# Keys, masks and context in block order, four move buffers and a new order of work in a four-stage attention kernel on one core

## The chip, the cores and the metric

The kernel runs on one core of a Trainium2 chip. The metric is the device time of one execution in microseconds, as the median of the runs; three runs of the kernel before gave 2930.28, 2932.72 and 2938.72 us. A profiled execution of the same program gives the trace that the rows below are read from. A core has TensorE (PE, with its weight loads as PEld), VectorE (DVE), ScalarE (ACT), GpSimd (POOL), and SyncE (SP), which here only issues DMAs. Everything is computed in float32.

## The reference

Four blocks follow one another. L0 and L3 are a cross-attention of the 128 query tokens of each of 16 batches over 120 context tokens, with one head; L1 is a cross-attention with its softmax over the tokens and a layer norm. Both are short. L2 is a decoder of six layers, and the change is in it alone:

```python
def step(t, p):
    tn = _ln(t, norm_g, norm_b)
    t = _mha(tn, tn, skv, sq, sow, sob, tgt_mask) + t      # self-attention, 128 keys
    tn = _ln(t, norm_g, norm_b)
    t = _mha(src, tn, ckv, cq, cow, cob, src_mask) + t     # cross-attention, 120 keys
    tn = _ln(t, pg, pb)
    t = t + (jax.nn.relu(tn @ w1 + b1) @ w2 + b2)          # feed-forward, 512 wide
    return (t, None)

def _mha(s, t, kv_w, q_w, o_w, o_b, mask):
    ...
    scores = jnp.einsum('bhqd,bhkd->bhqk', q, k) * D ** (-0.5)
    scores = jnp.where(mask[:, None] == 0, jnp.float32(-1000000000.0), scores)
    attn = jax.nn.softmax(scores, axis=-1)
    o = jnp.einsum('bhqk,bhkd->bhqd', attn, v)
    ...
```

Here t is 16 x 128 x 128, there are 16 heads of 64, and the context is 16 x 120 x 64. The result of a softmax does not depend on the order in which the keys stand, as long as scores, mask and values agree on it.

## The kernel before

`front` computes L0 and L1 (and combines the cross-attention's weights), `decoder` computes L2, `l3` the last block. The decoder handles 96 items, one for each batch of each layer, layer by layer. It is a software pipeline written out by hand: `body(n, at)` holds, for each engine, one fixed order of steps, each for an item n + k with k from -4 to 2, and this body is run for every n, in a hardware loop in the middle and unrolled at the ends (on SP also around each change of layer, where the weights of the next layer are loaded). One pass of the body is called a period below. What sets the order is only the sequence of these calls, engine by engine, and the semaphore waits in them.

An item's 16 heads are worked in four groups (g = 0 to 3) of four heads. For self-attention (`sa_`) and for cross-attention (`ca_`, `c_`) a group goes through these steps:

- PE `sa_scores`, `ca_scores` (line 1147): queries times keys, a score tile of 128 queries by 128 or 120 keys a head, in PSUM.
- DVE `masks` (line 1587): adds the mask and finds the row's minimum (the scores are negated).
- ACT `exps` (line 1355): exponentials, with the row sum.
- DVE `sa_over`, `ca_over` (lines 1607, 1611): reciprocal of the sums; POOL `sa_norm`, `ca_norm` (lines 1468, 1473): the scaling of the 128 x 512 (128 x 480) probabilities.
- DVE `turn_blocks` (line 1616): turns 32 x 32 blocks of the probabilities into `blocks`, reading every fourth key for each of the four blocks.
- SP `sa_move`, `ca_move` (lines 997, 1003): four DMAs that bring the blocks of 32 queries each together, from 32 (cross-attention: 30) partitions to 128 (120), into `pT`, which holds the probabilities with the keys on the partitions.
- PE `sa_outputs`, `ca_outputs` (lines 1171, 1181): probabilities times values; ACT or DVE copies the result out of PSUM.

There are two buffers each of `probs`, `blocks` and `pT` (`g % 2`), so a turning waits until the move two groups earlier has landed and a move waits until the outputs two groups earlier are done. All issues of moves stand in one queue, SP's. PSUM has eight banks: two each for the scores, one each for the outputs of the two attentions (with the transposes of the norms in them, `turn`, line 1097), and two (`pj`) that the projections, the values, the two out-projections and the feed-forward share. A step that writes to a bank first waits for the copy out of the bank's previous user (`free`, with the cyclic lists `s_users` to `pj_users`).

Around the attentions: `project_T` (line 1112) makes queries and keys of the turned and scaled norm (`sa_affine`, line 1335), copies by ACT or DVE (lines 1330, 1542) bring them to SBUF; `out_projection` (line 1187) and `add_out` (line 1645) end each attention; `stats`, `rstd` on POOL (lines 1442, 1444), `centre` (line 1571) and `turn` are the norm; `feed_up`, `relu_up` (lines 1209, 1637) and `feed_down` (line 1218) the feed-forward.

## Time and profile before

| | us |
|---|---|
| median of three runs (lowest, highest) | 2932.72 (2930.28, 2938.72) |
| the profiled execution | 2927.74 |
| its span, first to last instruction | 2925.8 |
| PE busy | 2522.2 (86%) |
| DVE busy | 2224.6 (76%) |
| ACT busy | 1853.2 (63%) |
| POOL busy | 1225.8 (42%) |

Busy time is the time in which an engine has an instruction under way. SP does not stand in the table: it only issues DMAs, and what its queue holds is read from its own timeline. The mean granted clock of TensorE over the span is 0.944 of its higher level. "Idle before" and a bracketed time in a timeline are the time in which an engine had nothing to do before the row, with what ended the wait.

### The profile page before, as it was taken

What the parts mean: (1) busy time and instruction counts of PE and PEld (TensorE: products, weight loads), DVE (VectorE), ACT (ScalarE), POOL (GpSimd) and SP (SyncE); (2) the same over time, 40 slices, a digit from 0 to 9 for tenths busy, and PEclk for the clock granted to TensorE, in tenths of its full rate; (3) what the DMA queues carried; (4) which work ended last, traced back from release to release, by engine and by line L of the source; (5) the groups of instructions that cost most, each with busy time, mean ns of one, the idle gap of its engine ahead of it and who ended that gap; (6) DMA issues with size and microseconds to landing.
All of it is one profiled execution on the core that took longest, in us unless ns stands there. A gap on an engine that the chain in (4) does not pass through costs nothing. (4 is left out here: it accounts for less than half of the span.)

```text
span 2925.8 us, 80454 instructions
## 1 busy us (share of the span) xinstructions
PE 2522.2 (86%) x21328; PEld 1990.3 (68%) x21328; DVE 2224.6 (76%) x9882; ACT 1853.2 (63%) x7641; POOL 1225.8 (42%) x2058
## 2 busy tenths in 40 slices
PE   7689889888888989888888888889888888888877
PEld 6567667676676767667676766767676676666655
DVE  3578888778877778788777887777787777878764
ACT  2376676666766666676666766666676666666642
POOL 1344444344444434444444444444344444444431
PEclk9899999899999989999989999999999989999986
DMA  6523333333223333222333232333222333332320
GB/s 151 121 71 74 75 75 74 104 83 77 73 70 78 96 90 75 73 72 73 94 89 82 73 76 72 89 87 86 72 72 73 78 97 86 76 75 69 76 62 26
DMA packets 486940, 235.08 MB, mean 80 GB/s; under 512 B 68093, under 2 KB 478821, under 8 KB 486885
## 3 DMA queue, kind: packets, MB, share of 16 engines
q1 hardware_dynamic: 486804, 233.98, 32.2%
q10 hardware_dynamic: 80, 0.49, 0.1%
q8 instruction: 19, 0.31, 0.0%
q14 instruction: 37, 0.30, 0.0%
HBM read 31.89 MB, written 1.05 MB: 11 GB/s over the span
## 5 line engine op out<-in xcount | busy, mean ns | idle before, releaser
L1468 POOL TENSOR_TENSOR L_probs<-L_probs,L_part 128x512 f32<-128x512 f32 x384 | 399.3, 1040 | 592.5 <-DVE L_part L1607 592.5
L1355 ACT ACTIVATE L_probs<-L_masked,L_least 128x128 f32<-128x128 f32 x1536 | 594.9, 390 | 49.7 <-DVE L_blocks L1616 45.9
L1355 ACT ACTIVATE L_c_probs<-L_c_masked,L_c_least 128x120 f32<-128x120 f32 x1536 | 582.2, 383 | 4.1 <-DVE L_c_blocks L1616 4.1
L1616 DVE STREAM_TRANSPOSE L_blocks<-L_probs 128x512 f32<-128x512 f32 x384 | 425.5, 1108 | 163.9 <-DMA L_pT<-L_blocks 159.4
L1473 POOL TENSOR_TENSOR L_c_probs<-L_c_probs,L_c_part 128x480 f32<-128x480 f32 x384 | 378.8, 986 | 232.8 <-DVE L_c_part L1611 226.8
L1587 DVE CUSTOM_DVE_ANT_0 L_c_masked<-bank,L_ca_mask_now 128x120 f32<-128x120 f32 x1536 | 342.2, 279 | 146.8 <-PE bank L1147 70.2
L1171 PE MATMUL bank<-L_pT,L_v 128*64 128x128 f32 x3072 | 266.7, 298 | 202.6 <-DMA L_pT<-L_blocks 202.4
L1616 DVE STREAM_TRANSPOSE L_c_blocks<-L_c_probs 128x512 f32<-128x512 f32 x384 | 426.1, 1110 | 1.0 <-DMA L_c_pT<-L_c_blocks 0.8
L1587 DVE CUSTOM_DVE_ANT_0 L_masked<-bank,L_sa_mask_now 128x128 f32<-128x128 f32 x1536 | 348.9, 282 | 36.6 <-PE bank L1147 36.4
L1171 PEld LDWEIGHTS bank<-L_pT,L_v 128*64 128x64 f32 x3072 | 181.7, 145 | 284.9 <-DMA L_pT<-L_blocks 246.2
L1181 PE MATMUL bank<-L_c_pT,L_ctx_vals 120*64 120x256 f32 x1536 | 253.3, 408 | 130.9 <-DMA L_c_pT<-L_c_blocks 130.8
L1330 ACT ACTIVATE L_oT<-bank 128x256 f32<-128x256 f32 x192 | 72.6, 378 | 404.2 <-PE bank L1171 404.2
L1442 POOL TENSOR_SCALAR L_ff_ve<-L_ff_mv 128x1 f32<-128x1 f32 x96 | 21.2, 221 | 703.0 <-DVE L_ff_mv L1554 703.0
L1147 PEld LDWEIGHTS bank<-L_keys_now,L_cqT 64*128 64x128 f32 x3072 | 219.8, 202 | 114.1 <-issue 111.1
L1355 ACT ACTIVATION_READ_ACCUMULATOR L_c_probs<-L_c_masked,L_c_least 128x1 f32 x1536 | 291.7, 190 | 0.0
L1355 ACT ACTIVATION_READ_ACCUMULATOR L_probs<-L_masked,L_least 128x1 f32 x1536 | 289.5, 188 | 0.0
L1147 PE MATMUL bank<-L_keys_now,L_cqT 64*128 64x120 f32 x3072 | 285.0, 308 | 1.9 <-ACT L_cqT L1330 1.7
L1147 PE MATMUL bank<-L_kT,L_qT 64*128 64x128 f32 x3072 | 267.8, 293 | 2.1 <-ACT L_qT L1330 2.1
L1187 PE MATMUL bank<-L_co,L_c_oT 128*128 128x128 f32 x1536 | 256.5, 335 | 0.8 <-issue 0.8
L1187 PEld LDWEIGHTS bank<-L_co,L_c_oT 128*128 128x128 f32 x1536 | 236.0, 243 | 16.3 <-issue 10.0
L1147 PEld LDWEIGHTS bank<-L_kT,L_qT 64*128 64x128 f32 x3072 | 203.4, 188 | 63.4 <-issue 37.9
L1112 PE MATMUL bank<-L_sa_tnT,L_wq 128*128 128x128 f32 x1536 | 225.3, 291 | 14.6 <-issue 4.8
(161 smaller groups left out, 4747.5 us busy)
## 6 DMA issues: line engine op xcount, KB each, us to landing
L_pT<-L_blocks SPq DMA_DIRECT2D x1536, 64.0 KB, 2.2
L_c_pT<-L_c_blocks SPq DMA_DIRECT2D x1536, 60.0 KB, 2.3
comb_q<-in_caqT SPq DMA_DIRECT2D x6, 512.0 KB, 3.9
comb_o<-in_L_xattn_ca_ow SPq DMA_DIRECT2D x6, 512.0 KB, 5.7
L_cq<-L_cq_all SPq DMA_DIRECT2D x12, 256.0 KB, 2.4
L_sa_wo<-in_L_xattn_sa_ow SPq DMA_DIRECT2D x6, 512.0 KB, 3.6
L_co<-L_co_all SPq DMA_DIRECT2D x6, 512.0 KB, 3.0
L_w<-in_L_xattn_ff_w SPq DMA_DIRECT2D x12, 256.0 KB, 2.9
```

What stands on the lines that cost most here:

```text
L1112: last = nc.tensor.matmul(out[:, j * S:(j + 1) * S], weights[:, c * 128:(c + 1) * 128], rhs, start=True, stop=True)
L1147: last = nc.tensor.matmul(bank[e][:, j * w:(j + 1) * w], queries[rows, p, :], keys(rows, p), start=True, stop=True)
L1171: last = nc.tensor.matmul(pv_b[e * D:(e + 1) * D, (j // 2) * S:(j // 2 + 1) * S], v[:, h * D:(h + 1) * D], pT[g % 2][:, :, j, :], start=Tr ...
L1181: last = nc.tensor.matmul(cpv_b[e * D:(e + 1) * D, 0:2 * S], ctx_vals[:, :], pairs[:, e], start=True, stop=True)
L1187: last = nc.tensor.matmul(bank[:, 0:E], oT[:, p, :], wo[:, p, :], start=(p == 0), stop=(p == NP - 1))
L1330: need, lambda out, in_, scale=1.0: nc.scalar.activation(out, in_, ACT.Copy, scale=scale))
L1355: last = nc.scalar.activation(probs[g % 2][:, j, 0:w], masked[g % 2][:, j, :], ACT.Exp, bias=least[:, h:h + 1], scale=-1.0, accum_out=tota ...
L1442: nc.gpsimd.tensor_scalar(st.ve[:, :], st.mv[:, 1:2], LN_EPS, None, ALU.add).then_inc(st.ve_done, 1)
L1468: nc.gpsimd.tensor_tensor(probs[g % 2][:, :, :], probs[g % 2][:, :, :], bcast(part[:, g * GH:(g + 1) * GH], [S, GH, S]), ALU.mult).then_in ...
L1473: nc.gpsimd.tensor_tensor(c_probs[g % 2][:, :, 0:SC], c_probs[g % 2][:, :, 0:SC], bcast(c_part[:, g * GH:(g + 1) * GH], [S, GH, SC]), ALU. ...
L1587: last = nc.vector.tensor_tensor_reduce(out=masked[g % 2][:, j, :], in0=bank[j % 2][:, (j // 2) * w:(j // 2 + 1) * w], in1=mask[:, :], sca ...
L1616: nc.vector.transpose(blocks[g % 2][:, :, :, :], probs[g % 2][:, :, :].rearrange("q h (c j) -> q j h c", j=BLK)).then_inc(ready[g], 1)
```

## The change

The keys of an item get another order, called block order: key 4c + j stands at place 32j + c (30j + c for the context). The probabilities then come out of the scores with the keys of each block side by side.

- The context and both masks are laid out in that order before the kernel starts (outside the measured time). The keys of self-attention get it by a second transpose, of the same norm with the columns of the identity in block order (`ident_blocks`); the norm's turned tile is twice as wide (`tn_rows`, `tn_blocks`), and ACT's affine copy works on both halves at once. Queries and values use the first half.
- `turn_blocks` reads 32 (or 30 and 2 zeros) keys side by side.
- `probs` and `c_probs` have four blocks of 32 a head; the exponentials and the scaling of the cross-attention write 30 of each 32.
- `blocks` and `pT` have four buffers instead of two, one for each group: a turning waits for the same group's move of the item before, a move for the same group's outputs of the item before.
- The move of cross-attention takes 32 source partitions to 128, as that of self-attention.
- Every engine's order of steps is new, and with it who copies what out of PSUM: ACT now makes both key copies, three of the four self-attention output copies and all four of cross-attention; DVE one of the two query copies of cross-attention, one of the two value copies and one output copy.

```diff
-        probs = [buf(f"probs{i}", [S, GH, S]) for i in range(2)]
+        probs = [buf(f"probs{i}", [S, GH, BLK, 32]) for i in range(2)]
...
-        blocks = [buf(f"blocks{i}", [S, BLK, GH, 32]) for i in range(2)]
+        blocks = [buf(f"blocks{i}", [S, BLK, GM * GH, 32]) for i in range(MOVES)]
...
+        ident_blocks = buf("ident_blocks", [S, BLK, S // BLK])
+        tn_rows, tn_blocks = sa.tnT[:, 0:S], sa.tnT[:, S:2 * S]
...
+                    def sa_move(i, k):
+
+                        need(blocks_ready[GM * i + GM - 1], k)
+                        need(pv_done[GM * i + GM - 1], k - 1)
+                        for b in range(BLK):
+                            sp.dma_start(pT[i][:, b, :, :], blocks[i][32 * b:32 * b + 32, :, :, :]).then_inc(pT_in[i], 16)
+
+                    def ca_move(i, k):
+                        need(cblocks_ready[GM * i + GM - 1], k)
+                        need(cpv_done[GM * i + GM - 1], k - 1)
+                        for b in range(BLK):
+                            sp.dma_start(c_pT[i][:, b, :, :], c_blocks[i][32 * b:32 * b + 32, :, :, :]).then_inc(cpT_in[i], 16)
...
-                        nc.tensor.transpose(bank[:, 0:S], st.z[:, :], ident[:, :]).then_inc(st.turned, 1)
+                        last = nc.tensor.transpose(bank[:, 0:S], st.z[:, :], ident[:, :])
+                        if st is sa:
+                            last = nc.tensor.transpose(bank[:, S:2 * S], st.z[:, :], ident_blocks[:, :, :].rearrange("p j c -> p (j c)"))
+                        last.then_inc(st.turned, 1)
...
-                        project_T(wk, sa.tnT[:, :], pj[i], i, k_done[i])
+                        project_T(wk, tn_blocks, pj[i], i, k_done[i])
...
-                            last = nc.scalar.activation(probs[g % 2][:, j, 0:w], masked[g % 2][:, j, :], ACT.Exp,
+                            last = nc.scalar.activation(probs[g % 2][:, j, :, 0:w], masked[g % 2][:, j, :].rearrange("q (b c) -> q b c", b=BLK), ACT.Exp,
...
-                        nc.vector.transpose(blocks[g % 2][:, :, :, :],
-                                            probs[g % 2][:, :, :].rearrange("q h (c j) -> q j h c", j=BLK)).then_inc(ready[g], 1)
+                        nc.vector.transpose(blocks[g // GM][:, :, g % GM * GH:(g % GM + 1) * GH, :],
+                                            probs[g % 2][:, :, :, :].rearrange("q h j c -> q j h c")).then_inc(ready[g], 1)
...
+    laid["ctxT"] = ctx.reshape(B, SC // BLK, BLK, CD).transpose(3, 0, 2, 1).reshape(CD, B, SC)
+    laid["sa_mask"] = sa_mask.reshape(B, S, S // BLK, BLK).transpose(0, 1, 3, 2).reshape(B, S, S)
```

GM, the groups in a move, is 1, and MOVES is 4. The two places in the order that matter below are the following. On SP, one pass of the loop's body before: `L2_pT0<-L2_blocks0` is a move of self-attention into buffer 0 and x4 are its four DMAs; the seven moves' rows are those of cross-attention groups 2 and 3, self-attention groups 2 and 3 of the item before, group 0, cross-attention groups 0 and 1, and self-attention group 1.

```order
L1065 UNCONDITIONAL_BRANCH
L846 ISA
L1003 DMA L2_c_pT0<-L2_c_blocks0 120x1x128 x4
L1003 DMA L2_c_pT1<-L2_c_blocks1 120x1x128 x4
L997 DMA L2_pT0<-L2_blocks0 128x1x128 x4
L997 DMA L2_pT1<-L2_blocks1 128x1x128 x4
L997 DMA L2_pT0<-L2_blocks0 128x1x128 x4
L1003 DMA L2_c_pT0<-L2_c_blocks0 120x1x128 x4
L1003 DMA L2_c_pT1<-L2_c_blocks1 120x1x128 x4
L997 DMA L2_pT1<-L2_blocks1 128x1x128 x4
```

The same pass after, with the buffer number now the group's.

```order
L1010 DMA L2_c_pT3<-L2_c_blocks3 128x1x128 x4
L1004 DMA L2_pT0<-L2_blocks0 128x1x128 x4
L1004 DMA L2_pT1<-L2_blocks1 128x1x128 x4
L1010 DMA L2_c_pT0<-L2_c_blocks0 128x1x128 x4
L1004 DMA L2_pT2<-L2_blocks2 128x1x128 x4
L1010 DMA L2_c_pT1<-L2_c_blocks1 128x1x128 x4
L1004 DMA L2_pT3<-L2_blocks3 128x1x128 x4
L1010 DMA L2_c_pT2<-L2_c_blocks2 128x1x128 x4
```

The two kinds of move alternate more closely, three groups of self-attention move in the pass of their own scores, and the cross-attention moves have 128 rows. On PE, the stretch around the two out-projections (`L_sa_wo`, `L_co`) before:

```order
L1171 MATMUL bank<-L_pT,L_v 64x128 x4
L1147 MATMUL bank<-L_keys_now,L_cqT 128x120 x4
L1187 MATMUL bank<-L_co,L_c_oT 128x128 x8
L1171 MATMUL bank<-L_pT,L_v 64x128 x4
L1147 MATMUL bank<-L_keys_now,L_cqT 128x120 x4
L1147 MATMUL bank<-L_kT,L_qT 128x128 x4
L1187 MATMUL bank<-L_sa_wo,L_oT 128x128 x8
L1097 MATMUL bank<-ident,L_ff_z 128x128
L1132 MATMUL bank<-L_wv,L_sa_tnT 128x512
L1097 MATMUL bank<-ident,L_sa_z 128x128
```

And after, from the two transposes of the self-attention norm to the transpose of the feed-forward norm:

```order
L1104 MATMUL bank<-ident,L_sa_z 128x128
L1106 MATMUL bank<-L_ident_blocks,L_sa_z 128x128
L1157 MATMUL bank<-L_keys_now,L_cqT 128x120 x4
L1157 MATMUL bank<-L_kT,L_qT 128x128 x4
L1191 MATMUL bank<-L_c_pT,L_ctx_vals 64x256 x2
L1197 MATMUL bank<-L_sa_wo,L_oT 128x128 x8
L1197 MATMUL bank<-L_co,L_c_oT 128x128 x8
L1122 MATMUL bank<-L_sa_tnT,L_wk 128x128 x4
L1181 MATMUL bank<-L_pT,L_v 64x128 x4
L1157 MATMUL bank<-L_keys_now,L_cqT 128x120 x4
L1122 MATMUL bank<-L_sa_tnT,L_wq 128x128 x4
L1104 MATMUL bank<-ident,L_ff_z 128x128
```

The two out-projections now stand together, key0 of the next item follows them, then outputs of group 0, scores, and query0; the feed-forward transpose keeps four steps between itself and the cross projection.

## Rows read from the trace of the kernel before

**Rows 1.** The page: busy time, share of the span, instructions of each engine.
```profile
PE 2522.2 (86%) x21328; PEld 1990.3 (68%) x21328; DVE 2224.6 (76%) x9882; ACT 1853.2 (63%) x7641; POOL 1225.8 (42%) x2058
```

**Rows 2.** Stretches: one undisturbed period, and two out-projections (columns in the first row).
```profile
core 0: us, PE busy (x) PEld busy (x) DVE busy (x) ACT busy (x) POOL busy (x), PEclk, DMA share, GB/s
310.60:337.94 27.34, 23.83 (x221) 18.70 (x219) 22.38 (x103) 18.84 (x79) 12.46 (x22) 1.00 0.30 74
...
1007.40:1010.60 3.20, 3.20 (x18) 3.12 (x16) 1.90 (x9) 0.00 (x0) 0.00 (x0) 0.58 0.42 103
357.20:359.10 1.90, 1.90 (x18) 1.82 (x16) 1.90 (x10) 0.00 (x0) 0.00 (x0) 1.00 0.38 94
```

**Rows 3.** Line 1637, the feed-forward's hidden rows, four instructions an item: durations, first, last.
```profile
L1637 DVE TENSOR_SCALAR L_hid<-bank,L_b x384: 340/343/353, 201.0 to 2882.4; 128x128 f32<-128x128 f32 x192
```

**Rows 4.** Waits of four periods, 310.6 to 419.9: total us, times, longest.
```profile
PE bank L1171 <- DMA L_pT<-L_blocks: 8.3, 4, 2.1
...
PE bank L1181 <- DMA L_c_pT<-L_c_blocks: 5.2, 8, 1.1
```

**Rows 5.** SP's queue in order of time: start, us, line, transfer; last row a weight load.
```profile
344.35 7.39 SPq L1003 DMA_DIRECT2D L_c_pT<-L_c_blocks  x8
351.84 7.80 SPq L997 DMA_DIRECT2D L_pT<-L_blocks  x12
...
521.42 0.59 SPq L911 DMA_DIRECT2D L_wk<-in_sa_k  x1
```

**Rows 6.** Line 997's moves: us from the start of an issue to its landing.
```profile
DMA to landing us min/median/max: 2.1/2.2/4.0
```

**Rows 7.** PE in order of time: start, us, line, matmul records, idle before in brackets.
```profile
355.94 0.66 PE L1171 MATMUL bank<-L_pT,L_v 128*64 128x128 f32 x8 [2.07 <-DMA L_pT<-L_blocks]
...
357.16 2.05 PE L1187 MATMUL bank<-L_co,L_c_oT 128*128 128x128 f32 x16
359.14 0.66 PE L1171 MATMUL bank<-L_pT,L_v 128*64 128x128 f32 x8
359.73 0.71 PE L1147 MATMUL bank<-L_keys_now,L_cqT 64*128 64x120 f32 x8
...
362.71 0.29 PE L1097 MATMUL bank<-ident,L_ff_z 128*128 128x128 f32 x1
362.84 1.03 PE L1132 MATMUL bank<-L_wv,L_sa_tnT 128*128 128x512 f32 x2
...
1005.85 0.66 PE L1171 MATMUL bank<-L_pT,L_v 128*64 128x128 f32 x8 [2.09 <-DMA L_pT<-L_blocks]
...
1007.40 3.31 PE L1187 MATMUL bank<-L_co,L_c_oT 128*128 128x128 f32 x16
```

**Rows 8.** DVE's groups, 310.6 to 419.9 (last: whole run): count, busy, mean ns, idle.
```profile
L1616 DVE STREAM_TRANSPOSE L_c_blocks<-L_c_probs 128x512 f32<-128x512 f32 x16 | 17.9, 1116 | 0.0
L1616 DVE STREAM_TRANSPOSE L_blocks<-L_probs 128x512 f32<-128x512 f32 x16 | 17.8, 1111 | 6.7 <-DMA L_pT<-L_blocks 6.7
...
L1571 DVE TENSOR_SCALAR L_ff_z<-t_all,L_ff_mv,L_ff_rstd 128x128 f32 x4 | 3.8, 942 | 0.7 <-issue 0.7
...
L1542 DVE COPY L_kT<-bank 128x512 f32<-128x512 f32 x4 | 2.8, 696 | 0.0
...
L1571 DVE TENSOR_SCALAR L_ca_z<-t_all,L_ca_mv,L_ca_rstd 128x128 f32 x4 | 1.3, 318 | 0.0
...
L271 DVE TENSOR_TENSOR front_probs<-front_probs,L_part 128x480 f32<-128x480 f32 x4 | 2.6, 658 | 0.1
```

**Rows 9.** POOL's groups of the same four periods, columns as before.
```profile
L1473 POOL TENSOR_TENSOR L_c_probs<-L_c_probs,L_c_part 128x480 f32<-128x480 f32 x17 | 16.8, 986 | 8.2 <-DVE L_c_part L1611 7.9
L1468 POOL TENSOR_TENSOR L_probs<-L_probs,L_part 128x512 f32<-128x512 f32 x16 | 16.6, 1040 | 23.9 <-DVE L_part L1607 23.9
```

**Rows 10.** ACT in order of time: one exponential, and a 512-column copy out of PSUM.
```profile
344.10 0.39 ACT L1355 ACTIVATE L_probs<-L_masked,L_least 128x128 f32<-128x128 f32 x1
...
345.92 0.60 ACT L1330 ACTIVATE L_cqT<-bank 128x512 f32<-128x512 f32 x1 [0.18 <-PE bank L1112]
```

More of the change, by code:

```diff
@@ L39 @@
 BLK = S // 32
+MOVES = 4
+GM = NG // MOVES
 MOVED = 16 * BLK
@@ L1164, in sa_outputs @@
                     def sa_outputs(g, k):
-                        wait(pe, pT_in[g], moved[k])
+                        wait(pe, pT_in[g // GM], moved[k])
                         need(v_ready[g // 2], k)
@@ L1334, in affine @@
                         need(st.turned, k)
-                        nc.scalar.activation(st.tnT[:, :], bank[:, 0:S], ACT.Identity, bias=offset[:, 0:1],
+                        nc.scalar.activation(st.tnT[:, :], bank[:, 0:st.turns * S], ACT.Identity, bias=offset[:, 0:1],
                                              scale=gain[:, 0:1]).then_inc(st.tnT_ready, 1)
@@ L1491, in set_sa_mask @@
                         nc.gpsimd.tensor_copy(sa_mask_now[:, :], rows_of(n + k, sa_mask)).then_inc(sa_mask_set, 1)
-                    if live(n, -1):
-                        sa_norm(3, -1)
+                    if live(n, 1):
+                        rstd(sa, 1)
+                    if live(n, -3):
+                        ca_norm(3, -3)
+                    if live(n, 0):
+                        sa_norm(0, 0)
+                    if live(n, 0):
+                        sa_norm(1, 0)
+                    if live(n, -2):
+                        ca_norm(0, -2)
                     if live(n, -1):
@@ L1537, in body @@
                     need, held = counted(dve, at)
-                    moved = moves(dve, n, (-3, -2, -1))
+                    moved = moves(dve, n, (-4, -3, -1))
                     def copy(out, in_, scale=1.0):
@@ L1626, in ca_blocks @@
                         held(cprobs_ready[g], k)
-                        landed = k if g >= 2 else k - 1
-                        hold(dve, cpT_in[(g - 2) % NG], moved[landed])
+                        hold(dve, cpT_in[g // GM], moved[k - 1])
                         turn_blocks(c_probs, c_blocks, g, cblocks_ready)
@@ L1698, in body @@
+                    if live(n, -1):
+                        ca_stats(-1)
                     if live(n, -3):
@@ L1756 @@
     laid["ffb1T"] = np.asarray(inputs["L2_xattn_ff_b1"]).reshape(L, NF, 128).transpose(0, 2, 1)
-    laid["ctxT"] = np.asarray(inputs["ctx_512"]).transpose(2, 0, 1)
+    ctx, sa_mask, ca_mask = (np.asarray(inputs[k]) for k in ("ctx_512", "mask_BxSxS_ik0", "mask_Bx1xS2_if1"))
+    laid["ctxT"] = ctx.reshape(B, SC // BLK, BLK, CD).transpose(3, 0, 2, 1).reshape(CD, B, SC)
+    laid["sa_mask"] = sa_mask.reshape(B, S, S // BLK, BLK).transpose(0, 1, 3, 2).reshape(B, S, S)
+    laid["ca_mask"] = ca_mask.reshape(B, 1, SC // BLK, BLK).transpose(0, 1, 3, 2).reshape(B, 1, SC)
     nc = bacc.Bacc("TRN2", target_bir_lowering=False, num_devices=1)
```

417 lines of the change are left out of this document (200 added, 217 removed).

## The prediction

> **What bounds the kernel now.** I read the page first, then one undisturbed period of the decoder loop, then the issuing queue. The page gives no engine as full: PE 86%, DVE 76%, ACT 63% [rows 1]. These are averages over a front, 96 items and a tail, so I look at one period. The period from 310.60 to 337.94 us lasts 27.34 us at clock 1.00; in it PE is busy 23.83, DVE 22.38, ACT 18.84, POOL 12.46 us [rows 2]. So none of the compute engines fills it. PE's missing 3.5 us are waits for the moves: over four such periods 8.3 us in front of the self-attention outputs (L1171) and 5.2 us in front of the cross-attention outputs (L1181), 3.4 us a period [rows 4].
>
> The moves are late because of the queue that issues them, not because of the transfer. On SP eight issues of c_pT take 7.39 us, 0.92 each, and twelve of pT take 7.80 us, 0.65 each [rows 5]. A period has 16 of each: 16 x 0.92 + 16 x 0.65 = 25.1 us of 27.34, or 92%. The reader sees it in the two stretches that touch: the c_pT issues run from 344.35 to 351.74, the move that group 2 waits for starts at 351.84, its fourth issue is at 351.84 + 3 x 0.65 = 353.8 [rows 5], its landing 2.2 us later [rows 6] at 356.0, and at 355.94 the outputs of group 2 start [rows 7]. The two buffers of each kind hold the order together: group 2 cannot be turned or moved before group 0 has landed and been used. **SP's queue is the bound; PE, 3.4 us below it, is next.**
>
> Three further numbers. The hidden-layer rows start at 201.0 for the first item; the last of them starts at 2882.4, the fourth instruction of its item, whose first is 0.8 earlier [rows 3]. So 95 periods take 2680.6 us, 28.22 each: 0.88 us above the undisturbed 27.34, 84 us in all, from the layer changes (18 loads each, 0.59 us of SP for one, [rows 5]) and from stretches at half clock. Outside these 95 periods lie 2925.8 - 2680.6 = 245 us.
>
> **The change part by part.**
>
> *The issuing queue.* All 32 issues of a period now have the shape that costs 0.65: 20.8 us instead of 25.1. That is 4.3 us off the bound, and SP falls behind PE.
>
> *Four buffers.* The wait of a turning for the move two groups earlier goes (6.7 us in four periods, [rows 8]), and so does the move's wait for the outputs two groups earlier. Nothing is added to a queue for it: a buffer comes free a whole period before it is wanted. From scores to outputs of a group a move now has at least 13 us in the new PE order, and needs some 10: exponentials 4 x 0.39 [rows 10], scaling 1.0 [rows 9], turning under 1.1, four issues and landing 3 x 0.65 + 2.2 = 4.2, and 2 for masks and hand-overs.
>
> *Turning.* Eight a period at 1.11 us, reading with a step of four elements [rows 8]. No contiguous turning stands in the trace, so I bound it: above by 1.11, below by half of that, 0.55, since the nearest rows, the 480-element multiplication in SBUF at 0.66 us and the 512-element copy at 0.70 [rows 8], leave little under 0.6. I take 0.65, by the first of them. DVE: 22.38 - 8 x 0.46 = 18.7 us a period, before the copies that it hands to ACT on balance (it keeps two of 512 and one of 256 columns, had one and four). Without any gain it would be 22.4. Both are below PE, so the turning alone moves nothing while DVE is in time.
>
> The trace has the turning at 2.2 ns an element against 1.4 for rows that read without a step [rows 8]. The Trainium skill (SBUF — State Buffer, Specifications) says that SBUF has 16-byte lines and every access that crosses to a new one pays, which a step of four fp32 does at each element; the trace agrees so far. By the Trainium skill (VectorE: DVE Perf Modes, The TRN2 errata), 58 + 512 cycles at 0.96 GHz make an estimate of 0.59 us for a turning at one element a cycle; DVE would then be 18.2 us, the sum the same.
>
> *PE.* One more transpose an item: between the start of a transpose and of the next instruction lie 0.13 us [rows 7]. 23.83 + 0.13 = 23.96 us a period. The widened affine copy (256 columns for 128) and the copies that ACT takes over (three of 256 columns for one of 512) cost it under 1 us of the 8.5 that it has free [rows 2].
>
> *POOL.* The c scaling is written as 16 rows of 30 instead of 4 of 120. 480 elements in 4 rows take 0.986, 512 in one row 1.040 [rows 9]: at 2.03 ns an element a row costs 4 ns more, twelve rows 0.05 us, covered by the 14.9 us a period in which POOL is idle [rows 2].
>
> *The new orders.* With SP out of the way PE sets the period if no hand-over is late. I laid the new PE order end to end with the rows' spacings (scores and outputs 0.6, the 16 matmul records of an out-projection 2.0, so the 8 of a projection 1.0, [rows 7]) and looked at each bank's next user. Most have over 1.5 us. Tight are: key0 to query0 in bank 6, 1.1 us for an ACT copy that begins 0.18 after the last matmul and lasts 0.60 [rows 10]; and the feed-forward norm, whose transpose comes 3.05 us after the cross projection, where the trace now has 362.71 - 359.14 = 3.57 us, 0.6 of it the slow centring at 0.94 against 0.32 [rows 7, 8]. I allow 0.3 us a period. Bounds of that term: nothing, and 1.9 us (below). **Period: 24.3 us.**
>
> That centring is slow where POOL's scaling follows directly on its rstd; the ca one, which only has small POOL work behind it, takes 0.32 [rows 8]. The Trainium skill (SBUF — State Buffer, Who interferes with whom) calls this an exclusive lock between a two-port DVE instruction and GpSimd. In the new POOL order the c scaling stands behind sa's rstd and the sa scaling behind ca's: by that rule sa's and ca's centring become the slow ones and ff's the quick one. With the rule ff's transpose is in time and the loss moves to places with over 1 us to spare.
>
> *Layer changes and clock.* Of the 84 us I keep 20: SP now has 24.3 - 20.8 = 3.5 us free a period for 18 x 0.59 = 10.6 us of loads, spread over eight periods. The half-clock stretches come behind PE's waits: after a wait of 2.09 us the cross projection took 3.31 us at 0.58 of the clock, elsewhere 2.0 at 1.00 [rows 2, 7]. Without waits of 2 us I expect few. Ends: 0 and 84.
>
> **Sum.** 245 + 95 x 24.3 + 20 = 2573 us of span, 353 less than 2925.8. The profiled execution took 2927.74, so 2575; the median of the runs is 5 us above it, which makes **2580**.
>
> **The rivals.**
>
> *Hand-overs bind.* The key0 copy stands on ACT behind a group of exponentials of 4 x 0.39 us [rows 10]. If that group regularly runs late, query0, up and the ca query behind it in the same bank each wait, about 1.5 us more a period: 25.8, and 245 + 95 x 25.8 + 30 + 7 = 2733. For it: single banks, in-order engines, margin 0.2 us. Against: ACT has over 4 us free.
>
> *The turning stays at 1.11.* DVE 22.4 of 24.3 us, 92% full, and a hand-over that has two turnings ahead of it comes 0.9 late: 25.2, and 245 + 95 x 25.2 + 25 + 7 = 2671 us. Against: 512-element rows at 0.7.
>
> *The c_pT issue stays dear* (the shape is not what costs; the change then doesn't do what it says): SP 25.1 a period again, with half of today's 2.2 us of gaps 26.2, and 245 + 95 x 26.2 + 40 + 7 = 2781 us. Against: pT's issues, same bytes but for a sixteenth, cost 0.65 in the very shape that c_pT gets.
>
> *Slower: POOL's rows.* If each short row had a start price, the four c scalings would grow. POOL's other work is 12.46 - 3.94 = 8.5 us; it overtakes today's 28.22 when one scaling costs over 4.9 us, five times now, 0.33 us a row. At 5.2 the period is 29.3 and the time 245 + 95 x 29.3 + 20 + 7 = 3056. Against: 4 ns a row by the rows above.
>
> **How the numbers follow.** Forecast 0.64 (2500 to 2640), hand-overs 0.19, turning 0.08, issue 0.05, POOL 0.03, and 0.01 that all gains are eaten by something unseen and nothing changes. Low end: period 23.7, 5 us of extras: 2508, and 13 less if the ramp at both ends shortens with the period: 2495. High end 2720, which takes in most of the hand-over rival and the turning; left out are the issue, POOL and the worse hand-overs, some 0.17. A measurement of this kernel tells 0.3% from no change. Faster 0.95, same 0.02, slower 0.03.
>
> **What would show it.** Right: c_pT issues 0.65 apart on SP; turnings near 0.65; no PE wait for a DMA in the loop; clock near 1.00; periods of about 24.3 with PE busy over 95%. Wrong: PE waiting for ACT's or DVE's copies at L1122 (hand-overs), turnings still at 1.1, SP busy over 90%, or a c scaling of several us.

## The result and the profile after

The changed kernel takes **2437.76 us** (median of four runs, 2437.27 to 2443.09), 0.8316 of the kernel before, whose four runs beside it have a median of 2931.50 us (95% interval of the ratio 0.8298 to 0.8334). The forecast was 2580 with a range of 2495 to 2720. The direction came out as forecast, and so did what held the kernel before; the gain is 494 us where 351 were expected, and the time lies below the range.

The page of the changed kernel, span 2434.5 us: busy time by engine, and TensorE's granted clock in 40 slices (tenths).

```profile
PE 2364.2 (97%) x21424; PEld 1895.9 (78%) x21424; DVE 1856.4 (76%) x9690; ACT 1892.5 (78%) x7833; POOL 1238.5 (51%) x2059
...
PEclk9899999999999999999999999999999999999987
```

Beside [rows 1]: PE's share goes from 86% to 97%. Its busy time falls by 158 us although it has 96 instructions more: part of the old busy time was waiting, as shown below, and part was work at the lower clock; how the 158 us divide was not separated. The granted clock is below 1.00 only in the front and at the end (it is 1.00 in every stretch between 183 and 2318 us); its mean over the span is 0.984 (0.944 before).

Stretches of the decoder loop, four periods and the first of them; columns as in [rows 2].

```profile
333.29:426.00 92.71, 92.71 (x865) 74.39 (x865) 74.28 (x397) 76.85 (x320) 50.28 (x85) 1.00 0.37 91
333.29:356.47 23.18, 23.18 (x217) 18.60 (x217) 18.57 (x100) 19.21 (x80) 12.57 (x22) 1.00 0.37 90
```

Read it against [rows 2]: a period lasts 23.18 us and PE is busy for 23.18 of them. There is no gap left, and the list of waits has no row for PE's matmuls in this stretch. DVE has 18.57, ACT 19.21, POOL 12.57: none is near.

SP's queue over one period, columns as in [rows 5], and then all cross-attention issues of the run (line 1010: duration ns min, median, max) with their landing in us.

```profile
333.73 2.48 SPq L1004 DMA_DIRECT2D L_pT<-L_blocks  x4
336.55 6.07 SPq L1010 DMA_DIRECT2D L_c_pT<-L_c_blocks  x8
342.72 5.18 SPq L1004 DMA_DIRECT2D L_pT<-L_blocks  x8
348.00 2.48 SPq L1010 DMA_DIRECT2D L_c_pT<-L_c_blocks  x4
350.58 2.48 SPq L1004 DMA_DIRECT2D L_pT<-L_blocks  x4
354.32 2.48 SPq L1010 DMA_DIRECT2D L_c_pT<-L_c_blocks  x4
```

```profile
L1010 SPq DMA_DIRECT2D L_c_pT<-L_c_blocks x1536: 542/603/1795, 165.0 to 2377.9; - x192
...
DMA to landing us min/median/max: 2.1/2.2/3.4
```

Four issues of either kind take 2.48 us, 0.62 each, or 0.65 with the step to the next move. Between the blocks stand gaps, the longest from 353.06 to 354.32, in which SP waits for turned blocks. Over the four periods from 333.29 to 426.00 us that is SP's one wait:

```profile
SPq L1010 <- DVE L_c_blocks L1634: 7.7, 12, 1.2
```

Neither these gaps nor SP's share tells that the queue no longer binds. In four periods of the kernel before SP waited about as long for turned blocks, 6.5 us (the row stands further down), and the 32 issues of a period (eight moves of four) at 0.65 us are 20.8 of 23.18 us, still 90%. What tells is the other side: PE, which waited 333 us over the run for moves in the kernel before (202.4 + 130.8), waits 9 us for them now (2.8 + 6.4).

Groups of the whole run: the turning, POOL's scalings, the three centrings, with columns as in [rows 8, 9].

```profile
L1634 DVE STREAM_TRANSPOSE L_blocks<-L_probs 128x512 f32<-128x512 f32 x384 | 266.5, 694 | 26.9 <-issue 21.3 <-POOL L_probs L1483 5.3
L1634 DVE STREAM_TRANSPOSE L_c_blocks<-L_c_probs 128x512 f32<-128x512 f32 x384 | 268.3, 699 | 2.2 <-POOL L_c_probs L1483 2.2
...
L1483 POOL TENSOR_TENSOR L_c_probs<-L_c_probs,L_c_part 128x480 f32<-128x480 f32 x384 | 381.7, 994 | 221.7 <-DVE L_c_part L1629 221.7
...
L1589 DVE TENSOR_SCALAR L_ca_z<-t_all,L_ca_mv,L_ca_rstd 128x128 f32 (+1 forms) x96 | 60.7, 632 | 0.1
L1589 DVE TENSOR_SCALAR L_ff_z<-t_all,L_ff_mv,L_ff_rstd 128x128 f32 (+1 forms) x96 | 33.4, 348 | 54.2 <-POOL L_ff_rstd L1459 54.2
L1589 DVE TENSOR_SCALAR L_sa_z<-t_all,L_sa_mv,L_sa_rstd 128x128 f32 (+1 forms) x96 | 30.3, 316 | 1.0 <-POOL L_sa_rstd L1459 1.0
```

The hidden rows, as in [rows 3], with the first and last start of the 384:

```profile
L1653 DVE TENSOR_SCALAR L_hid<-bank,L_b x384: 304/342/353, 194.2 to 2391.8; 128x128 f32<-128x128 f32 x192
```

The last item's first row starts 0.8 us earlier, so 95 periods take 2196.8 us, 23.12 each, slightly under the undisturbed 23.18 (the last periods are short). Outside them lie 2434.5 - 2196.8 = 237.7 us.

### The profile page after: what moved, and what is told of

Same layout as the page of the kernel before. It is cut to its first block and busy times, and to the rows that moved or that the text cites. A ratio compares the mean times of both kernels' runs of the same rounds, so it can differ in the third digit from the quotient of the medians.

```text
span 2434.5 us, 80834 instructions
## 1 busy us (share of the span) xinstructions
PE 2364.2 (97%) x21424; PEld 1895.9 (78%) x21424; DVE 1856.4 (76%) x9690; ACT 1892.5 (78%) x7833; POOL 1238.5 (51%) x2059
## 5 line engine op out<-in xcount | busy, mean ns | idle before, releaser
L1634 DVE STREAM_TRANSPOSE L_blocks<-L_probs 128x512 f32<-128x512 f32 x384 | 266.5, 694 | 26.9 <-issue 21.3
L1634 DVE STREAM_TRANSPOSE L_c_blocks<-L_c_probs 128x512 f32<-128x512 f32 x384 | 268.3, 699 | 2.2 <-POOL L_c_probs L1483 2.2
L1157 PE MATMUL bank<-L_keys_now,L_cqT 64*128 64x120 f32 x3072 | 262.8, 290 | 1.2 <-issue 1.1
L1181 PE MATMUL bank<-L_pT,L_v 128*64 128x128 f32 x3072 | 253.4, 286 | 3.1 <-DMA L_pT<-L_blocks 2.8
L1181 PEld LDWEIGHTS bank<-L_pT,L_v 128*64 128x64 f32 x3072 | 160.4, 136 | 110.6 <-issue 66.8
L1122 PEld LDWEIGHTS bank<-L_ca_tnT,L_cq 128*128 128x128 f32 x1536 | 186.6, 192 | 73.9 <-issue 73.9
L1157 PEld LDWEIGHTS bank<-L_keys_now,L_cqT 64*128 64x128 f32 x3072 | 201.7, 187 | 46.9 <-issue 34.4
L1340 ACT ACTIVATE L_c_oT<-bank 128x256 f32<-128x256 f32 x384 | 146.3, 381 | 108.5 <-PE bank L1191 108.4
L1122 PE MATMUL bank<-L_ca_tnT,L_cq 128*128 128x128 f32 x1536 | 223.3, 289 | 0.0
L1122 PE MATMUL bank<-L_sa_tnT,L_wk 128*128 128x128 f32 x1536 | 205.7, 277 | 4.0 <-ACT L_sa_tnT L1345 3.2
```

The source lines that it names most:

```text
L1122: last = nc.tensor.matmul(out[:, j * S:(j + 1) * S], weights[:, c * 128:(c + 1) * 128], rhs, start=True, stop=True)
L1157: last = nc.tensor.matmul(bank[e][:, j * w:(j + 1) * w], queries[rows, p, :], keys(rows, p), start=True, stop=True)
L1181: last = nc.tensor.matmul(pv_b[e * D:(e + 1) * D, (j // 2) * S:(j // 2 + 1) * S], v[:, h * D:(h + 1) * D], pT[g // GM][:, :, g % GM * GH + ...
L1340: need, lambda out, in_, scale=1.0: nc.scalar.activation(out, in_, ACT.Copy, scale=scale))
L1634: nc.vector.transpose(blocks[g // GM][:, :, g % GM * GH:(g % GM + 1) * GH, :], probs[g % 2][:, :, :, :].rearrange("q h j c -> q j h c")).t ...
```

## The experiments

Two theories stood at the start. The first is the prediction's: before, SP's queue is the bound; after, PE alone is. The second: the new orders, the four buffers or the faster turning carry the gain, and SP's queue only showed what the old order did. All times stand beside runs of the kernel before on the same chip, and ratios are to those.

| kernel | median us | ratio, 95% interval |
|---|---|---|
| changed, with 30-partition moves | 2750.01 | 0.9356 (0.9340 to 0.9372) |
| before, with 32-partition moves | 2533.05 | 0.8623 (0.8605 to 0.8642) |
| before, with four buffers | 2947.09 | 1.0031 (1.0019 to 1.0044) |
| before, with both | 2535.20 | 0.8625 (0.8611 to 0.8639) |
| changed, with the old orders | 2495.34 | 0.8487 (0.8473 to 0.8502) |
| changed, with two buffers | 2452.57 | 0.8339 (0.8315 to 0.8363) |
| changed, with the strided turning | 2447.65 | 0.8329 (0.8315 to 0.8342) |
| changed, keys by a stepped PE read | 2603.48 | 0.8856 (0.8838 to 0.8873) |
| changed, once more | 2440.49 | 0.8305 (0.8283 to 0.8327) |
| changed, two steps of PE exchanged | 2441.05 | 0.8309 (0.8289 to 0.8330) |
| changed, keys by the copy | **2426.10** | 0.8262 (0.8244 to 0.8280) |
| changed, three edits | 2448.22 | 0.8337 (0.8319 to 0.8354) |

### The shape of the moves, undone in the changed kernel

```diff
-                            sp.dma_start(c_pT[i][:, b, :, :], c_blocks[i][32 * b:32 * b + 32, :, :, :])
+                            sp.dma_start(c_pT[i][0:SC, b, :, :], c_blocks[i][32 * b:32 * b + SC // 4, :, :, :])
```

> The changed kernel with one part undone: the cross-attention moves take 30 source partitions to 120 again; nothing else differs. Theory (the bound of the kernel before was SP's queue, and the changed kernel is held by PE alone, at 23.18 us a period): SP gets 16 x 0.92 + 16 x 0.65 = 25.1 us of issues a period, above PE's 23.18, so the period is 25.1 to 26, PE shows waits for moves again, the layer changes cost again (18 loads x 0.59 on a full queue), and the time is 238 + 95 x 25.5 + 50 = 2710 us (2630 to 2770). A second claim of the theory: PE's busy time of a period, 23.18 in the changed kernel with no gap at all, goes up by 0.1 to 0.2 for each wait although PE's work is the same, since the last matmuls before a wait count as busy until their modelled end. Rival (the orders and the turning bought the gain, the shape of the issue is worth little): 2440 to 2480 us. Rival to the second claim (busy time is PE's work): PE busy stays at 23.18 a period and the gaps take all of the rest.

Measured: 2750.01 us, inside what the first theory gave and some 310 us above the changed kernel. Its SP queue over some 20 us, all its cross-attention issues, and a period:

```profile
735.85 7.90 SPq L1010 DMA_DIRECT2D L_c_pT<-L_c_blocks  x8
743.86 5.11 SPq L1004 DMA_DIRECT2D L_pT<-L_blocks  x8
749.06 3.63 SPq L1010 DMA_DIRECT2D L_c_pT<-L_c_blocks  x4
752.80 2.51 SPq L1004 DMA_DIRECT2D L_pT<-L_blocks  x4
```

```profile
L1010 SPq DMA_DIRECT2D L_c_pT<-L_c_blocks x1536: 847/868/1750, 166.0 to 2688.3; - x192
```

```profile
357.12:383.21 26.09, 23.46 (x218) 18.60 (x217) 18.68 (x100) 19.32 (x80) 12.54 (x22) 1.00 0.32 78
```

Each block of issues ends 0.1 us before the next begins: the queue is full. The period (median 25.92 us) is SP's 16 x 0.92 + 16 x 0.65 = 25.1 us and some 0.8 us of further small steps between issues. PE's waits are back: 144.8 us over the run at the cross-attention outputs, 138.3 at the self-attention ones. The periods at a layer change go up to 30.0 us again. So with the dear issue both the bound and the price of the layer changes come back. The second claim is seen too: PE runs the same instructions in the same order as in the changed kernel, but is now "busy" for 23.46 us a period against 23.18. Waiting has got into busy time.

### The shape of the moves alone, and the buffers alone

The kernel before with one line changed:

```diff
-                            sp.dma_start(c_pT[g % 2][0:SC, i, :, :], c_blocks[g % 2][32 * i:32 * i + SC // 4, :, :, :])
+                            sp.dma_start(c_pT[g % 2][:, i, :, :], c_blocks[g % 2][32 * i:32 * i + 32, :, :, :])
```

> The kernel before with one line changed: the cross-attention moves take 32 source partitions to 128. With four buffers as well the time was 2535 us. Theory (SP's queue is the bound, and the buffers only matter once it isn't): SP's 25.1 us of issues fall to 20.8, but with two buffers the moves of groups 2 and 3 still wait for the outputs of groups 0 and 1, so part of the gain goes into waits: period 24.3 to 26, time 2570 to 2720 us. Rival (two buffers are what holds the old order, and SP's queue only shows it): at most a third of the 404 us is gained, 2790 us or more.

Measured: 2533.05 us, better than the theory's own range. This one line, put into the kernel before, gives 405 us where the whole change gives 494. The shares depend on what comes first: the run above has everything but this line and gives 190 us, so that there the line is worth some 306. Its issues, SP's largest wait over the four periods from 680.8 to 776.2 us, and a period:

```profile
L1003 SPq DMA_DIRECT2D L_c_pT<-L_c_blocks x1536: 542/603/1962, 169.4 to 2471.7; - x192
```

```profile
SPq L1003 <- DVE L_c_blocks L1616: 12.0, 5, 2.4
```

```profile
343.68:367.52 23.84, 23.53 (x220) 18.71 (x217) 22.16 (x103) 18.72 (x79) 12.46 (x22) 1.00 0.36 88
```

The period is 23.84 us with 0.3 of shown gaps on PE, and SP waits 3.0 us a period for turned blocks. The loss to two buffers that the expectation held back did not come.

The kernel before with four buffers, the moves left at 30 partitions (here for self-attention; cross-attention alike, and the reads and writes of the buffers with g for g % 2):

```diff
-        blocks = [buf(f"blocks{i}", [S, BLK, GH, 32]) for i in range(2)]
+        blocks = [buf(f"blocks{i}", [S, BLK, GH, 32]) for i in range(NG)]
...
-        pT = [buf(f"pT{i}", [S, BLK, GH, 32]) for i in range(2)]
+        pT = [buf(f"pT{i}", [S, BLK, GH, 32]) for i in range(NG)]
...
-                        need(pv_done[(g - 2) % NG], k if g >= 2 else k - 1)
+                        need(pv_done[g], k - 1)
...
-                        landed = k if g >= 2 else k - 1
-                        hold(dve, pT_in[(g - 2) % NG], moved[landed])
+                        hold(dve, pT_in[g], moved[k - 1])
```

> The kernel before with four buffers each of blocks and turned probabilities, the moves of 30 partitions kept. Theory (SP's queue is the bound): SP stays at 25.1 us a period plus its own gaps, which get smaller since no move waits for outputs: period 25.6 to 26.8, time 2690 to 2860 us. Rival (buffers hold it): below 2600 us.

Measured: 2947.09 us, 0.3% above the kernel before. The expectation, that SP's own gaps would close, was wrong: over four periods of 27.3 us SP waits as long for turned cross-attention blocks as before. The first row is this kernel's (729.5 to 838.6 us), the second that of the kernel before (310.6 to 419.9).

```profile
SPq L1003 <- DVE L_c_blocks L1616: 7.4, 5, 1.5
```

```profile
SPq L1003 <- DVE L_c_blocks L1616: 6.5, 5, 1.3
```

Those gaps, some 1.7 us a period, are waits for DVE's turning, and more buffers do nothing for them. The changed kernel with 30-partition moves has hardly any of them (12.4 us over its whole run, 181.5 in the kernel before), so they belong to the old orders or to the slower turning; which of the two was not separated. Both edits together:

> The kernel before with two parts of the change: the cross-attention moves take 32 partitions to 128, and there are four buffers of blocks and turned probabilities; the order, the strided turning of 1.11 us and the key order stay. Theory: SP's 20.8 us no longer bind, DVE's 22.4 and PE's 23.2 do: period 23.5 to 25, 245 + 95 x 24.2 + 10 = 2554 us (2480 to 2640). Compared with the old orders on the new data it gives what the contiguous turning is worth in the old order: theory, 0 to 0.7 us a period, DVE being the second fullest engine. Rival (the turning is needed for the gain): period above 25.5, time above 2670 us.

Measured: 2535.20 us, within the interval of the 32-partition move alone. Four buffers add nothing in the old order.

### The new data under the old orders

The changed kernel with the sequences of all five engines, the lists of bank users and the shares of ACT and DVE as in the kernel before; of the list, PE's beginning:

```diff
-                    if live(n, 0):
-                        sa_scores(1, 0)
-                    if live(n, -2):
-                        ca_scores(0, -2)
-                    if live(n, 0):
-                        query(1, 0)
+                    if live(n, 0):
+                        query(0, 0)
+                    if live(n, -2):
+                        ca_query(1, -2)
+                    if live(n, -3):
+                        ca_outputs(1, -3)
...
```

> The changed kernel's data and buffers (block order, contiguous turning, 32 source partitions, four buffers) with the orders of the kernel before on all engines, and the copies shared out between ACT and DVE as before. Theory (SP was the bound, the new orders only use the room): SP 20.8, PE 23.3 to 23.5 a period, and the old order's waits for moves mostly go, since they came from SP: period 23.5 to 24.3, time 240 + 95 x 23.9 + 10 = 2520 us (2470 to 2570). Rival (the orders carry the gain): hand-overs of the old order that SP had hidden take its place, period 25 to 26.5 and time 2620 to 2780. On PE's work: where a period shows no gap, theory one says 23.3 to 23.5 (the 23.83 busy us of before held about 0.6 us of tails of waits), the rival that the new order's neighbours make PE's steps cheaper says 23.9 to 24.0.

Measured: 2495.34 us. With the 32-partition moves and four buffers already in, the block order with its contiguous turning takes 0.8625 to 0.8487, 40 us; the new orders take 0.8487 to 0.8316, 50 us. A period of this kernel and one of the kernel above:

```profile
343.08:366.67 23.59, 23.39 (x218) 18.83 (x218) 19.36 (x101) 19.02 (x80) 12.40 (x22) 1.00 0.36 89
```

```profile
345.61:369.68 24.07, 23.50 (x219) 18.68 (x217) 22.22 (x102) 18.69 (x79) 12.42 (x22) 1.00 0.36 87
```

DVE falls from 22.22 to 19.36 and the period from 24.07 to 23.59, in spite of the second transpose on PE. What in this step helps is argued and not shown by a run of its own: the turning is the part that gets quicker, and the old orders leave DVE, at 22.22 of 24.07 us, little room.

### The strided turning and two buffers under the new orders

```diff
-                                            probs[g % 2][:, :, :, :].rearrange("q h j c -> q j h c"))
+                                            probs[g % 2][:, :, :, :].rearrange("q h b c -> q h (b c)").rearrange("q h (c j) -> q j h c", j=BLK))
```

> The changed kernel with the turning reading every fourth key again (keys, masks and context in their natural order; the second transpose stays and gives the same columns as the first; the cross-attention scaling has 4 rows of 120 again). Theory: DVE goes from 18.57 to 18.57 + 8 x 0.41 = 21.9 us of a period of 23.18, still below PE, so the time moves little: 2440 to 2500 us, by hand-overs that come 0.4 to 0.8 us later at one or two places. Rival (the turning lies on a chain that has no slack): 25.2 us a period as the prediction's second rival had it, 238 + 95 x 25.2 = 2630 us or more.

Measured: 2447.65 us, ratio 0.8329, an interval that overlaps the changed kernel's two. The turning is dear again and moves nothing, first its row, then a period:

```profile
L1634 DVE STREAM_TRANSPOSE L_blocks<-L_probs 128x512 f32<-128x512 f32 x384 | 426.5, 1111 | 27.3 <-issue 21.0 <-POOL L_probs L1483 5.8
```

```profile
335.82:358.95 23.13, 23.13 (x220) 18.55 (x218) 20.83 (x100) 19.08 (x81) 12.56 (x22) 1.00 0.37 91
```

DVE is at 20.83 of 23.13 us and PE still has no gap. So the quick turning is worth some 40 us under the old orders (with the block order, above) and next to nothing under the new ones. The orders are worth 50 us with the quick turning (2495.34 to the changed kernel) and some 88 us without it (2535.20 to 2447.65): they make up for a slow turning, but not the other way round.

The changed kernel with two buffers each of blocks and turned probabilities, and the waits of the kernel before (cross-attention alike):

```diff
-        pT = [buf(f"pT{i}", [S, BLK, GM * GH, 32]) for i in range(MOVES)]
+        pT = [buf(f"pT{i}", [S, BLK, GM * GH, 32]) for i in range(2)]
...
-                        need(pv_done[GM * i + GM - 1], k - 1)
+                        need(pv_done[(i - 2) % NG], k if i >= 2 else k - 1)
...
-                        hold(dve, pT_in[g // GM], moved[k - 1])
+                        hold(dve, pT_in[(g - 2) % NG], moved[k if g >= 2 else k - 1])
```

> The changed kernel with two buffers each of blocks and turned probabilities instead of four; the waits are those of the kernel before, everything else stays. Theory (the new order needs four): the move of group 2 waits for the outputs of group 0, and the outputs of group 2 come 5.2 us after the end of those of group 0, where four issues and a landing need 4 x 0.62 + 2.2 = 4.7 us; behind it in SP's queue stand the cross-attention moves, so each is late too: period 25 to 28, time 2610 to 2900 us. Rival (two buffers are enough with SP no longer full): 2440 to 2500 us.

Measured: 2452.57 us; the rival is right. The undisturbed period is 23.18 without a gap. My own numbers (4.7 us needed, 5.2 there) said that it fits, and it does. What is left, by the ratios some 7 to 10 us with intervals that overlap, goes with PE's waits for self-attention moves at the layer changes and the ends, 13.2 us over the run (2.8 in four waits with four buffers):

```profile
PE bank L1181 <- DMA L_pT<-L_blocks: 13.2, 18, 1.7
```

### Is PE alone the bound?

Two kernels do without the second transpose. The first lets PE read the one transposed copy with a step of four columns:

```diff
-        tn_rows, tn_blocks = sa.tnT[:, 0:S], sa.tnT[:, S:2 * S]
+        tn_rows = sa.tnT[:, 0:S]
+        tn_blocks = tn_rows.rearrange("p (c j) -> p j c", j=BLK)
...
-                        if st is sa:
-                            last = nc.tensor.transpose(bank[:, S:2 * S], st.z[:, :], ident_blocks[:, :, :].rearrange("p j c -> p (j c)"))
```

> The changed kernel without the second transpose: the key projection reads the first transposed copy with a step of four columns instead; ACT's affine copy is 128 columns wide again. Theory (PE alone bounds the changed kernel, so what PE saves shows in the time): if PE reads with a step at full speed, PE loses 0.11 us a period (0.11 + 0.20 for the two transposes, 0.20 for one) and the time falls by 10 us to 2428. If the stepped read slows the eight key matmuls, each by 0.1, the time rises by 0.8 x 96 = 77 us to 2515. Rival (something else than PE bounds): no change, 2436 to 2441.

Measured: 2603.48 us, some 160 us slower than the changed kernel, twice the expected loss. The key matmuls' group, and a period:

```profile
L1121 PE MATMUL bank<-L_sa_tnT,L_wk 128*128 128x128 f32 x1536 | 383.7, 406 | 3.9 <-ACT L_sa_tnT L1344 3.1 <-DVE t_all L1660 0.8
```

```profile
353.46:378.40 24.94, 24.94 (x216) 19.61 (x215) 18.47 (x99) 19.10 (x80) 12.65 (x21) 1.00 0.35 84
```

A period has 16 such records, of 406 ns (277 in the changed kernel). It grows by 1.76 us net, and by 1.87 if the 0.11 us of the saved transpose are added back: 0.12 a record. PE is full at 24.94 again, so all of PE's loss is in the time.

The second projects the keys in plain order and lets ACT's copy out of PSUM put them in block order:

```diff
-                    copy(kT[:, 4 * i:4 * i + 4, :], pj[i][:, :].rearrange("p (c k) -> p c k", c=4))
+                    copy(kT[:, 4 * i:4 * i + 4, :].rearrange("p c (j k) -> p c j k", j=BLK), pj[i][:, :].rearrange("p (c k j) -> p c j k", c=4, j=BLK))
```

> The changed kernel without the second transpose: the keys are projected from the one transposed copy, and ACT's key copies out of PSUM write them in block order, reading PSUM with a step of four. Theory (PE alone bounds): PE saves 0.11 us an item (0.11 + 0.20 for two transposes, 0.20 for one), 10 us in all, 0.4%, if ACT's two key copies stay near 0.60 us; up to 1.0 us each would cost nothing either except at the first key copy, whose end stands 0.5 us ahead of its next user on PE. Rival (something else than PE bounds the period): no change within 0.2%. Rival for a loss: the stepped read doubles the copies to 1.2 us, the first query projection waits 0.1 us a period and the time rises by 10 us.

Measured: 2426.10 us beside 2440.49 for the changed kernel on the same chip, ratios 0.8262 (0.8244 to 0.8280) and 0.8305 (0.8283 to 0.8327), 14 us or 0.6% less. The key copy's group, and a stretch of four periods:

```profile
L1338 ACT ACTIVATE L_kT<-bank 128x512 f32<-128x512 f32 x192 | 114.7, 597 | 90.7 <-PE bank L1120 85.6
```

```profile
330.29:422.56 92.27, 92.27 (x861) 73.84 (x860) 74.28 (x396) 76.43 (x320) 50.28 (x85) 1.00 0.37 91
```

That is 23.07 us a period, all of it busy. The stepped copy takes 597 ns, as the plain one did. PE's saving, 0.11 us a period, arrives whole: 95 x 0.11 = 10 us, the rest is within the spread. This kernel is the fastest of all, quicker than the changed one. The changed kernel beside it, for the measure:

> The changed kernel itself once more, as the measure for the three runs beside it on the same chip: 2430 to 2450 us, ratio to the kernel before 0.830 to 0.834.

It gave 2440.49 us.

### Does PE's work depend on the order?

```diff
-                    if live(n, 0):
-                        sa_outputs(0, 0)
                     if live(n, -2):
                         ca_scores(3, -2)
+                    if live(n, 0):
+                        sa_outputs(0, 0)
```

> The changed kernel with two neighbours exchanged in PE's order: the cross-attention scores of group 3 ahead of the self-attention outputs of group 0. Between the step before and the step after the spacings are now 0.99 + 0.59 + 0.64 us; a score step that is followed by outputs of 64 columns takes 0.55 instead of 0.64 in the trace. Theory (PE alone bounds, and a step's price depends on its neighbour): 0.05 to 0.1 us an item, 5 to 10 us, 0.2 to 0.4% faster. Rival (a switch between kinds of step costs the same in whatever order, as the old and the new order, whose quickest spacings add up to the same 22.95 + 0.11 and 23.05 us, suggest): no change.

Measured: 2441.05 us, period 23.17: no change, the rival's time. The score step went on taking 0.64 us and the output step 0.59 in their new places, so outputs behind a score step do not make it cheaper. PE's timeline of the changed kernel shows another reading of the 0.55 us (first two columns: start, duration):

```profile
298.68 0.71 PE L1157 MATMUL bank<-L_keys_now,L_cqT 64*128 64x120 f32 x8
299.22 0.62 PE L1157 MATMUL bank<-L_kT,L_qT 64*128 64x128 f32 x8
299.77 0.65 PE L1191 MATMUL bank<-L_c_pT,L_ctx_vals 120*64 120x256 f32 x4
...
305.60 0.71 PE L1157 MATMUL bank<-L_keys_now,L_cqT 64*128 64x120 f32 x8
306.24 1.16 PE L1122 MATMUL bank<-L_sa_tnT,L_wq 128*128 128x128 f32 x8
```

Two score steps side by side take 0.54 and 0.55 us from start to start, one that stands alone takes 0.64. The exchange left it alone between two steps of other kinds. Whether an order that pairs it saves that tenth was not tried.

The last kernel has this exchange, the keys by the copy, and a third edit, on PE (and on ACT the copies of the two outputs ahead of the query copy):

```diff
-                    if live(n, 0):
-                        query(1, 0)
-                    if live(n, 0):
-                        value(0, 0)
                     if live(n, -1):
                         sa_outputs(3, -1)
                     if live(n, -3):
                         ca_outputs(1, -3)
+                    if live(n, 0):
+                        query(1, 0)
+                    if live(n, 0):
+                        value(0, 0)
```

> The changed kernel with three edits together: no second transpose (key copies write block order), the exchange of cross-attention scores 3 and self-attention outputs 0, and on PE the self-attention outputs of group 3 and cross-attention outputs of group 1 ahead of the second query and first value projection, with ACT's two copies of those outputs ahead of its query copy. Theory (PE alone bounds, neighbours matter): 0.11 + 0.1 + 0.2 us an item, 25 to 39 us, 1.0 to 1.6% faster. If neighbours don't matter: 10 us, 0.4%. Rival (the second query copy, which comes 0.15 us ahead of its next user on PE, is late): slower by 0.1 to 0.5 us a period, up to 48 us.

Measured: 2448.22 us, slower than the saved transpose alone, and not by the mechanism that I had named. The undisturbed period is 23.03 us (23.07 with the copy edit alone), so the second query copy is in time and the order is worth 0.04. But the earlier outputs of group 3 meet late moves at the layer changes:

```profile
PE bank L1179 <- DMA L_pT<-L_blocks: 23.9, 26, 2.2
```

That is 24 us in 26 waits, 20 of them at the outputs of group 3 at the five layer changes, against 2.5 us in five waits with the copy edit alone, and more than the 4 us that the order saves. The 95 periods take 2199.3 us, 17 more than with the copy edit alone; the rest of the difference lies outside them.

## Why the prediction was wrong on the size

**SP as the bound, the issue's price, the place after it: right.** c_pT issues went from 0.92 to 0.65 us apart (median duration 868 ns with the 30-partition shape, 603 ns with the other), SP has less to do than PE, and nearly all of PE's waits for moves went. The one line alone gives 82% of the gain. That this issue stays dear is refuted.

**PE's work: the step that failed.** The prediction took 23.83 us, PE's busy time in a period of before, as the work that PE has to do, and added 0.13 for the second transpose. Busy time held waiting. The kernel with keys by the copy has PE instructions of the same number (21328, as in [rows 1]) and kinds as the kernel before, and runs them without a gap in 23.07. So 0.76 of the 23.83 were waiting. The records show how: in [rows 7] the step at 359.14 is drawn for 0.66 us but the next starts at 359.73, 0.59 later, since each matmul's record runs on past the start of the next one. Ahead of a wait this overhang counts as busy, and a wait shorter than it shows no gap at all. The same is seen twice more: the kernel before goes from 23.83 to 23.53 busy us with the 32-partition line alone, and the changed kernel from 23.18 to 23.46 when its waits are put back. PE's order is no cause: the kernel before with the 32-partition line has the old order, and the shortest distances of its 31 steps over the loop add up to 23.06 us; the old orders on the new data, with the second transpose, came down to 23.2 us in their quickest periods. The Trainium skill (Perfetto Trace Analysis, Identifying the Most-Contended Engine) warns that TensorE's busy share is no good measure of how near it is to its limit, because pipelined instructions look smaller in the trace. The warning holds here, with 0.76 us of 23.83 misread, but the direction does not: busy time was too large. A better reading was at hand: the steps' starts, with the four that a shown wait stretches set back to their usual distance, add up to about 23.25 us in the period of before. By that some 0.6 of the 0.76 us stand at the four shown waits; that the last 0.2 are waits too short to show a gap is argued by subtraction.

**The sum.** The second transpose costs 0.11 (0.13 expected). The hand-overs, 0.3 allowed, cost nothing: in the changed kernel's trace the key0 copy ends at 305.72, and query0, which waits for it, starts at 306.24, right behind the step ahead of it. (The rival put the margin at 0.2 us; the prediction's own numbers, 1.1 less 0.18 and 0.60, make it 0.3, and 0.5 were there.) So the period is 23.18 for 24.3: 95 x 1.12 = 106 us of the miss. Layer changes and clock, 20 allowed, measure -5 (95 periods less 95 x 23.18), 25 us. The stretches outside are 238 us for 245, 7; a second execution of the changed kernel has 244 there, so this part is spread and luck. Together 138 of the 138.5 us between 2573 and 2434.5. The 20 was right for the old places of the loads: in the kernel before with the 32-partition line, 95 periods exceed 95 median ones by 20 us, with the old orders on the new data by 18. The new orders take even that.

**The range** was too short below because its low end, 23.7, still rested on busy time as PE's work; 23.07 + 0.11 was outside.

**The turning: right.** 0.69 us for 0.65 forecast, DVE 18.57 for 18.7, and "moves nothing while DVE is in time" is what the strided run shows. The rival that gave 25.2 us with the turning at 1.11 is refuted with it: the period there is 23.2.

**Four buffers: half right.** Nothing is lost by them, but that the two buffers "hold the order together" was wrong: four gain nothing in the old order, and two cost some 10 us at most in the new, which the intervals do not set apart from nothing.

**POOL's rows: right that they cost little.** A c scaling takes 994 ns, 8 more than before, where 50 were reckoned with. **Centring:** with the new POOL order ff's became quick (0.35 us) and ca's slow (0.63), as forecast; sa's stayed quick (0.32) where a slow one was forecast. In the trace the sa centring runs from 293.72 to 294.03, and POOL's next scaling begins only at 293.94, since POOL waited for DVE. Ca's, from 307.92 to 308.55, runs beside scalings (307.43 to 308.47 and the next). So here the slow centring goes with a scaling that is under way, and what stands in POOL's order decides only if POOL is busy.

**Clock: right.** Without the waits of 2 us the granted clock stays at 1.00 through the loop, up to 2318 us. A wait of that length does not always bring it down, though: the prediction's stretch at 1.00, from 357.20, itself comes behind a wait of 2.07 us [rows 2, 7]. What makes the difference was not looked into.

## What to carry over

Before trusting TensorE's busy time as its work, add up the distances between the starts of its steps and set those after a wait back to the usual: in this kernel the busy time of a waiting period held 3% of waiting. When one queue binds, look first at what a single entry of it costs in each shape that it comes in; here one line alone gave four fifths of what a rewrite of layout, buffers and orders gave. The gains of edits that make room for the same engine do not add up: the line is worth 405 us alone and 306 behind all the rest, the turning some 40 us under the old orders and next to nothing under the new.

## What the runs showed of the hardware

- A DMA issue on SP from 30 partitions to 120 takes 868 ns, from 32 to 128 it takes 603, though it moves 64 KB instead of 60. Why the smaller one costs more was not tested. The Trainium skill (DMA: Bandwidth & Descriptors, Why a DMA increments its semaphore by 16 and not by 1) states that the number of DMA engines a transfer uses is the largest up to 16 that divides both of its outer sizes, and that the issuing sequencer writes the rest of the semaphore's count itself; by that the first shape uses 15 engines and needs such a write. No run here shows whether that is the 0.27 us.
- Reading a moving operand of fp32 with a step of four elements costs PE 0.12 us for each 128-column record here (16 a period, 1.87 us); reading PSUM with the same step costs ACT nothing (597 ns for 512 columns either way); for DVE's turning in SBUF it is 1.11 against 0.69 us.
